# Plain fp32 weights in resident buffers in place of staged high and low splits, and GpSimd left with the small roots, in a transformer block on eight cores

### What does this kernel compute?

```python
h = layernorm(x) * (1 + ca) + sa                    # x is (2, 1024, 256), rows from silu(c) @ wmod
xn = layernorm(h, g_norm)
q, k, v = xn @ Wq, (xn @ Wkv)[..., :128], (xn @ Wkv)[..., 128:]     # 16 heads of q, one head of k and v
q, k = 4 * l2norm(q), 4 * l2norm(k)
out = softmax(q @ k.T) @ v                          # per head, all 1024 keys
x = x + ga * layernorm(out.reshape(B, N, 2048) @ Wout, g_out)
h = layernorm(x) * (1 + cb) + sb
top = top_k(h @ router_w.T, 2)                      # 8 experts, softmax over the two
y = sum over the two of weight * (silu(gate) * up) @ w2      # gate, up = split(h @ w1), 176 each
x = x + gb * y
```

### What was edited?

Every weight is loaded as plain fp32 into a buffer of its own, all loads being sent ahead without a wait on a split (w1 and w2 wait until the early buffers beneath them are free). No weight is split; the operands that meet a weight (xT, oT, hT, aT) are kept whole in fp32 too, written by ScalarE alone. The three fp32r passes over weights become one fp32 product. Scores and weighted values keep their high and low parts. GpSimd's work is cut to the roots: the seven additions to psums that it did, and the modulation of row pairs 2 and 3, go to VectorE.

```diff
-        wq_sb = sb("wq_sb", [P, 2, 4, KC, BANK], F32R, mid)
-        xT = sb("xT", [P, 2, KC, N], F32R, mid)
+        wq_sb = sb("wq_sb", [P, 4, KC, BANK], F32, queries)
+        xT = sb("xT", [P, KC, N], F32, queries)
...
@@ block.sync
-            for n in range(2, len(PIECES)):
-
-                sp.wait_ge(piece_lo, n - 1)
-                load_piece(n)
+            for i in (2, 3):
+                sp.dma_start(wq_sb[:, i, :, :].rearrange("p k f -> p (k f)"), wq[i, :, :]).then_inc(dma_wq[i], 16)
+            for i in range(4):
+                sp.dma_start(wout_sb[:, 4 * i:4 * i + 4, :].rearrange("p h f -> p (h f)"), wout[i, :, :]).then_inc(dma_wout[i], 16)
+
+            for job in ("xt3", "kt3", "mod1", "mod2"):
+                sp.wait_ge(ready(job), nth(job))
+            for i in range(4):
+                sp.dma_start(w1_sb[:, i, :, :, :].rearrange("p k e f -> p (k e f)"), w1[i, :, :]).then_inc(dma_w1[i], 16)
+            sp.dma_start(w2_sb[:, :, :].rearrange("p r f -> p (r f)"), w2).then_inc(dma_w2, 16)
...
@@ block.gpsimd
-            def modulate(p):
-            def split_lo(n):
-            def add_step(t):
...
-            power("a0")
-            power("b0")
-            power("a1")
-            pool.wait_ge(wkv_hi, 1)
-            nc.gpsimd.tensor_tensor(wkv_sb[:, LO, :, :], wkv_raw[:, :, :], wkv_sb[:, HI, :, :], ALU.subtract).then_inc(wkv_lo, 1)
-            modulate(2)
-            modulate(3)
-            split_lo(1)
...
+            for name in ("a0", "b0", "a1", "b1", "k0"):
+                power(name)
             query_norm(0, 0)
             query_norm(0, 1)
-            split_lo(2)
             power("k1")
...
+            for g in range(1, GROUPS):
+                query_norm(g, 0)
+                query_norm(g, 1)
+            for name in ("c0", "d0", "c1", "d1"):
+                power(name)
...
@@ block.scalar
-                nc.scalar.copy(hi, src).then_inc(piece_hi, 1)
...
+            def whole(job, dst):
+                act_e.wait_ge(ready(job), nth(job))
+                nc.scalar.copy(dst, place(job)[:, 0:dst.shape[-1]]).then_inc(free(job), 1)
...
-                    nc.scalar.copy(oT[:, HI, c * BANK:(c + 1) * BANK], pO[:, c, :]).then_inc(o_hi_ready, 1)
+                    nc.scalar.copy(oT[:, c * BANK:(c + 1) * BANK], pO[:, c, :]).then_inc(o_ready, 1)
...
@@ block.vector
-                    if p < 2:
-                        ins = scale_shift(z[:, t, :], src, t, factor, (mod[:, SCALE, :], mod[:, SHIFT, :]))
-                    else:
-                        ins = nc.vector.tensor_scalar(z[:, t, :], src, mv[:, t, 0:1], factor, ALU.subtract, ALU.mult)
+                    ins = scale_shift(z[:, t, :], src, t, factor, (mod[:, SCALE, :], mod[:, SHIFT, :]))
...
-                if g and j == 0:
-                    for c in range(CH):
-                        dve.wait_ge(o_hi_ready, CH * (g - 1) + c + 1)
-                        nc.vector.tensor_tensor(oT[:, LO, c * BANK:(c + 1) * BANK], pO[:, c, :], oT[:, HI, c * BANK:(c + 1) * BANK],
-                                                ALU.subtract).then_inc(o_lo_ready, 1)
-                if j and t not in POOL_ADDS:
+                if j:
...
@@ block.tensor
-                        for s, (a, m) in enumerate(PASSES):
-                            mm = pe.matmul(place(job), xT[:, a, k, t * P:(t + 1) * P], wq_sb[:, m, quarter, k, :],
-                                           start=(s == 0 and k == 0), stop=(s == 2 and k == KC - 1))
+                        mm = pe.matmul(place(job), xT[:, k, t * P:(t + 1) * P], wq_sb[:, quarter, k, :], start=(k == 0), stop=(k == KC - 1))
...
-                        for s, (a, m) in enumerate(PASSES):
-                            mm = pe.matmul(place(job)[:, i * D:(i + 1) * D], oT[:, a, h * P:(h + 1) * P], wout_sb[:, m, first_head(g) + h, :],
-                                           start=(s == 0), stop=(s == 2))
+                        mm = pe.matmul(place(job)[:, i * D:(i + 1) * D], oT[:, h * P:(h + 1) * P], wout_sb[:, first_head(g) + h, :],
+                                       start=True, stop=True)
...
-                        for s, (a, m) in enumerate(PASSES):
-                            mm = pe.matmul(pS[n % 2][:, e, 0:2 * INNER], hT[:, t, a, k, :], w1_sb[:, m, i, k, e, :],
-                                           start=(s == 0 and k == 0), stop=(s == 2 and k == KC - 1))
+                        mm = pe.matmul(pS[n % 2][:, e, 0:2 * INNER], hT[:, t, k, :], w1_sb[:, i, k, e, :], start=(k == 0), stop=(k == KC - 1))
...
-                    for s, (a, m) in enumerate(PASSES):
-                        mm = pe.matmul(pO[:, t, 0:D], aT[:, a, r, :], w2_sb[:, m, row, :], start=(r == 0 and s == 0), stop=(r == RT - 1 and s == 2))
+                    mm = pe.matmul(pO[:, t, 0:D], aT[:, r, :], w2_sb[:, r, :], start=(r == 0), stop=(r == RT - 1))
...
@@ the fixed lists, the additions to psums by GpSimd and the order at the start
-POOL_ADDS = (5, 6, 7, 27, 28, 29, 30)
-DVE_START = ["st3", ">a1", "<b0", "n0", "<a1", "first2", "first3", "xt0", "first1", "split0", ">b1", ">k0", "vl0", "<b1",
-             "<k0", "ks0", "qs00", "xt1", "qs01", "xt2", "qt00", "vl1", "xt3", "qt01", "kt0", "vl2", "vl3", ">k1", "<k1",
+DVE_START = ["st3", ">a1", "<b0", "n0", "<a1", "first1", "first2", "first3", ">b1", ">k0", "vl0", "<b1",
+             "<k0", "ks0", "qs00", "qs01", "qt00", "vl1", "qt01", "kt0", "vl2", "vl3", ">k1", "<k1",
              "ks1", "ks2", "ks3"]
```

More of the change, by code:

```diff
@@ L44 @@
 SHIFT, SCALE, GATE = 0, 1, 2
-PIECES = [("wq", i) for i in range(4)] + [("wout", i) for i in range(4)] + [("w1", i) for i in range(4)] + [("w2", i) for i in range(2)]
 PIECE = 2 * KC * 2 * INNER
-WORDS = {"wq": KC * BANK, "wout": 4 * D, "w1": PIECE}
-W2_ROWS = (6, RT - 6)
 JOB_BANKS = (
@@ L64 @@
     BANK_JOBS.setdefault(_bank, []).append(_job)
-HALVED = ("xt", "kv", "kt", "qp", "qt", "ht", "at")
+HALVED = ("kv", "kt", "qp", "qt")
 BANK_OF = {job: bank for bank, jobs in BANK_JOBS.items() for job in jobs}
@@ L162, in block_program @@
         qn = sb("qn", [P, GH, DH])
[L163 to L166, removed]
+        router_sb = sb("router_sb", [P, KC, E])
+        hT = sb("hT", [P, TILES, KC, P])
+        wkv_sb = sb("wkv_sb", [P, KC, 2 * DH])
         logits = sb("logits", [P, E])
@@ L176, in block_program @@
         route = sb("route", [P, TILES, E])
-        mid = ExitStack()
-        wq_sb = sb("wq_sb", [P, 2, 4, KC, BANK], F32R, mid)
-        xT = sb("xT", [P, 2, KC, N], F32R, mid)
[L182 to L190, removed]
+        qT = sb("qT", [P, 2, 2, COLS], F32R)
+        kT = sb("kT", [P, 2, N], F32R)
+        v = sb("v", [P, 2, KT, DH], F32R)
+        p32 = sb("p32", [P, 3, COLS])
+        phi = sb("phi", [P, 3, COLS], F32R)
+        plo = sb("plo", [P, 2, COLS], F32R)
+        wout_sb = sb("wout_sb", [P, HEADS, D])
+        oT = sb("oT", [P, COLS])
+        queries = ExitStack()
+        wq_sb = sb("wq_sb", [P, 4, KC, BANK], F32, queries)
+        xT = sb("xT", [P, KC, N], F32, queries)
+        queries.close()
+        late = ExitStack()
+        act = sb("act", [P, TILES, ROWS], F32, late)
+        aT = sb("aT", [P, RT, P], F32, late)
+        o_sb = sb("o_sb", [P, TILES, D], F32, late)
+        sb("to_xT_end", [P, 4 * KC * BANK + KC * N - TILES * ROWS - RT * P - TILES * D], F32, late)
+        silu = sb("silu", [P, 2, 2, INNER], F32, late)
         early = ExitStack()
-        before = 4 * 2 * KC * BANK + 2 * KC * N + 2 * N + 4 * COLS + 2 * N + 8 * COLS
-        sb("kept_beside_early", [P, before], F32, early)
         x_rest = sb("x_rest", [P, KT - TILES, D], F32, early)
@@ L198, in block_program @@
         wmod_sb = sb("wmod_sb", [P, 3, KC, BANK], F32, early)
-        sb("to_wout_end", [P, 2 * HEADS * D - (KT - TILES) * D - KT * D - KT * DH - 3 * KC * BANK], F32, early)
-        wkv_raw = sb("wkv_raw", [P, KC, 2 * DH], F32, early)
-        wkv_sb = sb("wkv_sb", [P, 2, KC, 2 * DH], F32R, early)
         early.close()
[L204 to L212, removed]
+        w1_sb = sb("w1_sb", [P, 4, KC, 2, 2 * INNER], F32, late)
+        w2_sb = sb("w2_sb", [P, RT, D], F32, late)
         late.close()
@@ L242, in block_program @@
         dma_mod = [sem(f"dma_mod{c}") for c in range(3)]
-        raw_in = [sem(f"raw_in{i}") for i in range(2)]
+        dma_wq = [sem(f"dma_wq{i}") for i in range(4)]
+        dma_wout = [sem(f"dma_wout{i}") for i in range(4)]
+        dma_w1 = [sem(f"dma_w1{i}") for i in range(4)]
+        dma_w2 = sem("dma_w2")
         (cond_exp, silu_ready, constants, dve_chain, root_in, root_out, root_done, pool_chain, pool_root) = map(sem, (
             "cond_exp silu_ready constants dve_chain root_in root_out root_done pool_chain pool_root").split())
[L246 to L251, removed]
+        (z_normed, v_ready) = map(sem, "z_normed v_ready".split())
+        (scores_ready, phi_ready, p32_ready, plo_ready, psum_added, pv_done, o_ready) = map(sem, (
```

(136 more changed lines are left out.)

27 lines of the change are left out of this document (8 added, 19 removed).

### What does the profiler show before the change?

How to read it: one execution, slowest core, us unless ns; L and a number is a source line. 1 busy time by engine, 2 the same in 40 slices (tenths; PEclk the granted TensorE clock), 3 DMA queues, 4 the chain that set the end, 5 groups by cost and what they waited for, 6 DMA issues and landing times.

```text
span 237.8 us, 2730 instructions; the slowest of 8 cores (236.1 to 237.8 us)
## 1 busy us (share of the span) xinstructions
PE 189.8 (80%) x912; PEld 153.0 (64%) x912; DVE 189.1 (80%) x310; ACT 118.9 (50%) x224; POOL 100.6 (42%) x90
## 2 busy tenths in 40 slices
PE   0684667948999891999899949579968879998994
PEld 0432547826878570787787737458647668896994
DVE  1599966575279999959993999999999999788452
ACT  2016158752587956058638917635914353425330
POOL 0127685160484899412403971911454940410000
PEclk9998575995999998599999999999997979999999
DMA  4981040220000013004300043340000000000000
GB/s 99 279 281 40 20 156 4 88 67 21 0 0 3 1 49 127 0 0 121 113 13 1 0 134 112 101 141 0 3 0 0 0 0 0 3 1 0 3 22 22
DMA packets 4701, 12.04 MB, mean 51 GB/s; under 512 B 848, under 2 KB 2384, under 8 KB 4688
## 3 DMA queue, kind: packets, MB, share of 16 engines
q1 hardware_dynamic: 4688, 11.88, 16.2%
HBM read 11.61 MB, written 0.26 MB: 50 GB/s over the span
## 4 chain that ended last, share of the span: by engine, by line
DVE 52%; PE 23%; issue 9%; POOL 8%; ACT 4%; DMA 3%; SPq 0%; POOLq 0%; DVEq 0%
DVE plo L885 15%; DVE psums L898 9%; PE pS L1025 6%; PE pO L1080 4%; DVE acc L747 4%; PE pS L1059 3%; PE pO L1040 3%; DVE stats L610 3%; DMA x_own<-in_x 3%; DVE root_t L647 3%; POOL root_y L359 2%; POOL pool_t L366 2%; DVE z L671 1%; DVE qT L685 1%; ACT q_squares L509 1%
## 5 line engine op out<-in xcount | busy, mean ns | idle before, releaser
L885 DVE TENSOR_TENSOR plo<-p,phi 128x1024 fp32r<-128x1024 f32 x32 | 55.0, 1721 | 9.8 <-ACT p L539 9.4
L1059 PE MATMUL pS<-qT,kT 128*128 128x512 f32 x192 | 54.1, 421 | 2.2 <-DVE kT L685 1.3
L1059 PEld LDWEIGHTS pS<-qT,kT 128*128 128x128 f32 x192 | 37.0, 202 | 11.0 <-DVE kT L685 1.5
L1080 PE MATMUL pO<-phi,v 128*128 128x512 f32 x128 | 37.7, 418 | 5.5 <-DVE oT L889 5.5
L535 ACT ACTIVATE phi<-pS 128x1024 fp32r<-128x1024 f32 x32 | 33.4, 1043 | 14.6 <-PE pS L1059 14.6
L1080 PEld LDWEIGHTS pO<-phi,v 128*128 128x128 f32 x128 | 25.7, 203 | 12.4 <-issue 6.2
L539 ACT ACTIVATE p<-pS 128x1024 f32<-128x1024 f32 x32 | 33.4, 1043 | 0.0
L898 DVE TENSOR_TENSOR psums<-psums,p 128x1024 f32<-128x1024 f32 x17 | 28.9, 1700 | 0.0
L359 POOL TENSOR_TENSOR root_y<-root_v,pool_c 128x1 f32<-128x1 f32 (+2 forms) x10 | 10.2, 1026 | 38.7 <-DVE root_v L640 38.7
L401 POOL TENSOR_TENSOR psums<-psums,p 128x1024 f32<-128x1024 f32 x7 | 18.7, 2677 | 13.1 <-ACT p L539 9.1
L1080 PE MATMUL pO<-plo,v 128*128 128x512 f32 x64 | 21.4, 417 | 3.4 <-DVE plo L885 3.3
(11 more groups left out here) (195 smaller groups left out, 329.9 us busy)
## 6 DMA issues: line engine op xcount, KB each, us to landing
raw<-in_w SPq DMA_DIRECT2D x4, 704.0 KB, 4.2
raw<-in_wq SPq DMA_DIRECT2D x4, 512.0 KB, 6.6
raw<-in_wout SPq DMA_DIRECT2D x4, 512.0 KB, 3.3
wmod_sb<-in_wmod SPq DMA_DIRECT2D x3, 512.0 KB, 8.2
x_rest<-in_x SPq DMA_DIRECT2D x3, 256.0 KB, 7.7
raw<-in_w SPq DMA_DIRECT2D x1, 768.0 KB, 4.4
raw<-in_w SPq DMA_DIRECT2D x1, 640.0 KB, 3.9
x_own<-in_x SPq DMA_DIRECT2D x1, 256.0 KB, 6.4
```

The costliest lines, as they stand in the source:

```text
L885: nc.vector.tensor_tensor(plo[:, t % 2, :], p32[:, t % 3, :], phi[:, t % 3, :], ALU.subtract).then_inc(plo_ready, 1)
L1059: mm = pe.matmul(pS[t % 2][:, c, :], kT[:, a, j * P:(j + 1) * P], qT[:, g % 2, m, c * BANK:(c + 1) * BANK], start=(s == 0), stop=(s == 2))
L1080: mm = pe.matmul(pO[:, c, :], v[:, a, j, :], moving[:, c * BANK:(c + 1) * BANK], start=(j == 0 and s == 0), stop=(j == KT - 1 and s == 2))
```

### How long did it take before?

| | before |
|---|---|
| time, median of 3 | 239.94 us (239.77 to 240.0) |
| span of the profiled execution | 237.8 us (cores 236.1 to 237.8) |
| TensorE matmul busy | 189.8 us (80%), 912 instructions |
| VectorE busy | 189.1 us (80%), 310 |
| ScalarE busy | 118.9 us (50%), 224 |
| GpSimd busy | 100.6 us (42%), 90 |
| chain that ended last | VectorE 52%, TensorE 23%, issue 9%, GpSimd 8% |

### What was expected?

VectorE was taken to set the pace in attention, with TensorE above it after the change. Sum: 240 - 12 - 13 - 4 + 3 = 214 us, put at 215 for new stalls, range 207 to 225.

### Did it help?

New time over old: 0.9075, so faster.

| | before | after |
|---|---|---|
| time | 239.86 us (239.67 to 240.0, 4 runs) | 217.7 us (217.03 and 218.42) |
| ratio | | 0.9075, 95% interval 0.9037 to 0.9114 |
| span of the profiled execution | 237.8 us | 215.2 us (cores 211.4 to 215.2) |
| mean granted clock, the two dies (four cores each) | 0.906, 0.901 | 0.968, 0.960 |
| TensorE matmul busy | 189.8 us, 912 instructions | 189.9 us, 790 |

Two further timed runs of the changed kernel (231.6 and 233.3 us) had some cores at a granted clock near 0.84 and are left out of the time and of the ratio. The kernel became 9.3% faster.

What follows compares the result with a forecast made beforehand.

Steps and rivals of the forecast that it cites:

- Contention, 25 us of VectorE time: Attention stage: contention adds 32 x 0.49 + 17 x 0.57 = 25 us to VectorE's subtractions and additions; nearly all goes.
- The split of the gain over the groups: Attention stage: 12 us off group 0 and 13 us off groups 1 to 3.
- The start, 4 us: Start of the kernel: 4 us saved, as modulation moves to VectorE but splits and low parts go.
- The price of fp32 on TensorE: TensorE, 512 columns: 0.43 us per fp32 instruction, 0.85 a product, against about 0.68 for the three fp32r passes replaced.
- The tail, +3 us: Expert tail, where TensorE is full: about 3 us longer; an up job grows by 0.4 us, a down row by 0.07.
- The work taken off VectorE: VectorE loses the low parts of oT, xT, hT and aT: 12 us, part of it waited for.
- The feared case: TensorE: 0.89 us is the full-clock price, a product costs 1.7 us, about 69 us more work, kernel 275 us; slower 0.06.

### Why was the prediction right, and where its terms were off?

The main cause: before the change GpSimd ran long subtractions of two SBUF operands for the low parts of the weights, and while they ran they held up VectorE instructions, which set TensorE's pace in attention. Taking only these subtractions off GpSimd, with staging and three-pass products kept, brought the old kernel from 240.2 to 217.7 us; taking all of GpSimd's long work off brought it to 215.9 us. (In both ScalarE copied the weight in place of the subtraction, so they show the time and not a usable product.) The full change measured 217.7 us. Putting a GpSimd load of about the old length (103.6 us busy, 100.6 before) whose results nobody reads into the changed kernel raised it to 266.2 us, of which some 10 us go with a lower granted clock. The long work could also have cost time by making GpSimd's roots queue behind it; in attention before the change none of TensorE's waits ended with a result of GpSimd's, and no run tests this by itself.

**Contention, 25 us of VectorE time: right.** The forecast took the excess of VectorE's subtractions for plo (the low part of the exponentials) and its additions to psums (their sums) over their clean price. It measured 32 x (1.721 - 1.223) + 17 x (1.700 - 1.219) = 24.1 us, and the clean price of an addition was 1.22 us and not 1.13, which was the part of one that lay on the chain. The forecast also put VectorE near 25 us of work in a group of eight steps, below TensorE's 31, so that TensorE would take over the pace. It did: in the last three groups VectorE was busy for 23.4 us a group and TensorE for 27.9 of 28.4, and TensorE's share of the chain went from 23% to 70%.

**The split of the gain over the groups: wrong in both terms, and nearly cancelling.** The forecast put 12 us on the first group of eight heads and 13 us on the other three; they gave 3.5 and 18.8 us. The sum came out 2.7 us off because 8.5 us too much met 5.8 too little, which is luck. TensorE was already busy for 28.3 of the 30 us from 60 to 90 us in the old kernel, so the VectorE time saved there was not on the path; the largest gap that went was the stall on the modulation rows and the low part of oT (5.0 us of waiting). In all TensorE's gaps in this group fell from 7.8 to 1.9 us while its busy time rose from 34.3 to 36.7 us. In the other three groups its gaps fell from 15.1 to 1.6 us, and its busy time from 88.8 to 83.6 us, at a mean granted clock of 0.98 in place of 0.94 (0.83 to 0.87 from 180 to 200 us in the old kernel, 1.00 in the last attention steps of the new one). So some 5 of the 18.8 us lie in TensorE's own time, for which the forecast had no term, and what raised the clock no run shows. The error was to divide the saving by where VectorE was slow, instead of by where TensorE stood idle.

**The start, 4 us: right** (4.3 us). Without a long GpSimd instruction beside them VectorE's instructions on z (the normalised rows) take 0.48 us instead of 0.7 to 1.1, so it does all of the modulation and is still earlier. TensorE's waits there for results of VectorE fell from 8.3 to 1.2 us, while its waits for z, which ScalarE finishes, rose from 3.0 to 5.6 and a wait of 1.1 for ScalarE's xT came in.

**The price of fp32 on TensorE: right.** The forecast had to choose between 0.89 us and about 0.43 us for one instruction of 512 columns, two of which make a product, and it read a clock that had just risen into a stretch of eight such instructions. The profile writes a granted clock of 1.00 for that whole stretch, so the rise itself is not in its rows; but the last of the eight was recorded at 0.59 us, and that is what every such instruction for the queries is recorded at after the change, with starts 0.43 us apart. At a granted clock of 1.00 after the change four such instructions, two products, took 1.72 us, 0.86 us a product, against 0.68 us for three fp32r passes. The Trainium skill ("FP8 and Floating Point Precision", section "TensorE Precision Notes") counts four passes through the array for a true fp32 product. The rows nearly agree: 0.86 us against 0.227 us for one fp32r pass is 3.8.

**The tail, +3 us: right in kind, measured +4.0.** TensorE was full there before and after, so its price showed undiminished: an up job (the first product of an expert) went from 1.92 to 2.37 us, a row of a down job (the second) from 0.36 to 0.43 us. Only the waits for the low parts of hT and aT, 0.7 us, were saved. The forecast's own prices, 0.4 us for eight up jobs and 0.07 for 22 rows, give 4.7 us; it wrote 3 without saying what it took off.

**The work taken off VectorE: smaller than it looks.** The forecast took 12 us of low parts off VectorE, part of it waited for. With these low parts put back alone the spans of the changed kernel rose by 4 to 5 us, judged on the two groups of four cores whose clock was granted at 0.93 or more; the device times, 237.1 to 242.9 us, carry a clock of 0.81 to 0.85 on other cores. That is about what plain fp32 costs in the tail. The fp32 weights as such were no gain: with contention gone, the kernel with three-pass products took 215.9 us (its low parts of weights being plain copies) and the one with fp32 weights 217.7 us. Their worth was that they needed no subtraction at all.

Together: 240 - 4.3 - 3.5 - 18.8 + 4.0 = 217.4 us, where the forecast summed to 214 and said 215. The feared case, 1.7 us for an fp32 product at full clock and 275 us in all, did not occur.

### What carries over to other kernels?

Where instructions of one shape have a mean well above their median, as 1.72 against 1.23 us here, some of them are being held up: look at what another engine runs at the same moment before you cut their work. Long two-operand work on GpSimd is not free because GpSimd is idle; here some 40 us of it cost 22 us of the kernel. One more copy by ScalarE in its place left the kernel at 217.7 us, but a copy is not the subtraction, so it shows where the time went and is no remedy. And when a supporting engine gets faster, read the saving from the idle time of the engine that becomes the limit, stage by stage.

### What did the runs show of the hardware?

Not every VectorE instruction is held. The old kernel's accumulation into acc, which reads one operand from PSUM, had a mean of 481 ns before the change and 483 ns after, and four of them beside a GpSimd subtraction (204.86 to 207.79 us) took 0.50 us each. But a tensor_scalar with a single SBUF operand was held: of the two for gate_sign, 128 x 256, one took 2.48 us beside a GpSimd subtraction and the other 0.29 us, and both take 0.29 us after.

Which instruction is held goes by which began first. A subtraction of VectorE's that began at 147.24 us, 0.44 us before a GpSimd subtraction, took 1.22 us; one that began at 134.69 us, 0.57 us after one, took 3.70 us.

It works in the other direction too, and this remains in the changed kernel. GpSimd and VectorE, from 59 us:

```profile
59.20 0.20 POOL L343 TENSOR_TENSOR pool_t<-pool_t 128x4 f32<-128x4 f32 x1
...
59.35 1.23 DVE L757 TENSOR_TENSOR plo<-p,phi 128x1024 fp32r<-128x1024 f32 x1 [3.90 <-ACT p L449]
59.49 1.14 POOL L344 TENSOR_SCALAR pool_t<-pool_t 128x4 f32<-128x4 f32 x1
...
60.49 1.22 DVE L765 TENSOR_TENSOR psums<-psums,p 128x1024 f32<-128x1024 f32 x1
...
60.71 1.06 POOL L345 TENSOR_TENSOR pool_r<-pool_t 128x4 f32<-128x4 f32 x1
```

The last two GpSimd operations, on four columns, take 0.19 and 0.20 us at 84 us, where VectorE is free, and 1.14 and 1.06 us here, where each begins just after one of VectorE's instructions on 1,024 columns.
